# Fewer gathers up front, then one gather and one store in turn on GpSimd's queue

### What is the reference?

```python
x = L0_attn_x                                   # (32, 256, 128) fp32: 8192 tokens of 128
qkv = einsum('bnd,ed->bne', x, W_qkv)           # W_qkv (384, 128)
attn = softmax((q * 128**-0.5) @ k.T, axis=-1)  # for each of the 32 batches
x = layernorm(x + attn @ v)
# MoE: 8 experts, each token goes to its best 2 of softmax(x @ gate_w.T)
h = silu(x_sorted @ w1[e]) * (x_sorted @ w3[e]) # w1, w3 (8, 128, 256)
y = h @ w2[e]                                   # w2 (8, 256, 128)
out = layernorm(x + sum over the two experts of score * y)
```

### What does the change do?

The first batch of gathers is 32 blocks and not 40. In the loop each round (two values of f) issues, twice, one gather if blocks are left to fetch and one store if a finished block is left; before, a round issued three gathers, or, once all blocks were fetched, up to three stores. With `SINGLES` = 58, the gathers of the loop now lie in the rounds f=0 to f=30 (before: f=0 to f=14), two in each, and the stores start at f=2 (before: f=16), two in each. The code after the loop is the same.

```diff
-    FIRST_GATHERS = 40
+    FIRST_GATHERS = 32
...
             for f in range(0, SINGLES, 2):
 
                 deviation2(f, 2)
-                if fetched < BLOCKS:
-                    for n in range(fetched, min(fetched + 3, BLOCKS)):
-                        gather(n)
-                    fetched = min(fetched + 3, BLOCKS)
-                else:
-                    for n in range(sent, min(sent + 3, f)):
-                        scatter_out(n)
-                    sent = min(sent + 3, f)
+                for _ in range(2):
+                    if fetched < BLOCKS:
+                        gather(fetched)
+                        fetched += 1
+                    if sent < f:
+                        scatter_out(sent)
+                        sent += 1
             for n in range(sent, SINGLES - 1):
                 scatter_out(n)
```

### What does the profiler show before the change?

One profiled execution on the slowest core, in us unless ns is written; L12 is line 12 of the kernel. 1 busy time (PEld: TensorE's weight loads), 2 busy tenths in 40 slices (PEclk: granted clock), 3 DMA queues, 4 the chain that ended last, 5 costly groups with the idle time before them and its releaser, 6 DMA issues.

```text
span 393.4 us, 9838 instructions
## 1 busy us (share of the span) xinstructions
PE 350.3 (89%) x2847; PEld 334.5 (85%) x2847; DVE 280.0 (71%) x1243; ACT 260.6 (66%) x685; POOL 199.8 (51%) x345
## 2 busy tenths in 40 slices
PE   6999999999999254799999999999999999999950
PEld 4898888888888243699999999999999999999940
DVE  2688888888889999455546777667776777777760
ACT  3677888888788322377777777777777777766610
POOL 4023322322322513777753666766666766555681
PEclk9999999999999855599999999999999999999985
DMA  7812222312300100222210111111111111100110
GB/s 224 223 43 80 75 67 60 98 55 71 96 31 28 60 28 8 59 57 58 58 52 17 37 36 45 38 35 36 40 36 37 35 42 35 35 22 23 35 34 13
DMA packets 25890, 21.27 MB, mean 54 GB/s; under 512 B 2920, under 2 KB 23792, under 8 KB 25840
## 3 DMA queue, kind: packets, MB, share of 16 engines
q1 hardware_dynamic: 21744, 12.00, 10.4%
q0 software_dynamic: 4096, 8.66, 7.5%
HBM read 12.00 MB, written 8.65 MB: 52 GB/s over the span
## 4 chain that ended last, share of the span: by engine, by line
PE 69%; DVE 15%; ACT 6%; POOL 3%; issue 3%; DMA 2%; DVEq 0%; SPq 0%; POOLq 0%
PE bank L770 34%; PE bank L779 16%; PE bank L670 5%; PE bank L691 4%; ACT prob L550 3%; DVE hid L833 3%; PE bank L662 3%; PE bank L656 2%; DVE nmax L819 2%; PE bank L680 2%; PE bank L763 2%; DVE stats L842 2%; POOL out_dram L496 2%; DMA rows_all<-rows,token 1%; DVE best L860 1%
## 5 line engine op out<-in xcount | busy, mean ns | idle before, releaser
L770 PE MATMUL bank<-xT_all,w_now 128*128 x1240 | 166.0, 278 | 1.0 <-ACT xT_all L606 0.8
L770 PEld LDWEIGHTS bank<-xT_all,w_now 128*128 128x128 f32 x1240 | 153.0, 194 | 1.5 <-issue 1.5
L616 ACT ACTIVATE w_now<-w 128x512 f32 x155 | 96.4, 624 | 20.5 <-DVE act_tab L1126 13.5
L611 ACT ACTIVATE act<-bank 128x256 f32<-128x256 f32 x155 | 59.4, 383 | 57.6 <-PE bank L770 56.5
L1146 DVE TENSOR_TENSOR gated<-act,bank 128x256 f32<-128x256 f32 x155 | 64.5, 416 | 43.0 <-ACT act L611 41.2
L779 PE MATMUL bank<-w2s,gated 128*128 x620 | 94.5, 275 | 0.1
L779 PEld LDWEIGHTS bank<-w2s,gated 128*128 128x128 f32 x620 | 81.5, 192 | 0.3 <-issue 0.3
L476 POOL DMA_INDIRECT rows_all<-rows,token x64 | 62.1, 971 | 30.4 <-issue 15.0
L1154 DVE SCALAR_TENSOR_TENSOR rows_all<-bank,rows_all 128x128 f32 x155 | 53.6, 346 | 27.3 <-issue 26.2
L496 POOL DMA_INDIRECT out_dram<-rows_all,token x64 | 63.9, 999 | 17.3 <-issue 11.3
L670 PE MATMUL bank<-xT,y 128*128 128x256 f32 x128 | 36.2, 407 | 4.5 <-ACT y L538 4.5
(11 more groups left out here) (143 smaller groups left out, 460.9 us busy)
## 6 DMA issues: line engine op xcount, KB each, us to landing
xin<-in_L_attn_x_dram SPq DMA_DIRECT2D x32, 128.0 KB, 2.2
rows<-rows_all SPq DMA_DIRECT2D x15, 272.0 KB, 2.7
w<-in_L_ffn_w_dram SPq DMA_DIRECT2D x2, 1024.0 KB, 7.7
w2s<-in_L_ffn_w_dram SPq DMA_DIRECT2D x2, 512.0 KB, 7.5
rows_all<-rows,token POOLq DMA_INDIRECT x64, 2.5
out_dram<-rows_all,token POOLq DMA_INDIRECT x64
rows<-rows_all SPq DMA_DIRECT2D x2, 136.0 KB, 1.9
w_in<-in_L_attn_W_qkv_dram SPq DMA_DIRECT2D x1, 192.0 KB
```

The lines of the kernel that those rows point to most:

```text
L611: act.activation(act1[:, item % 2], h_ps[item % 2][:, 0:HC * P], ACT.Silu).then_inc(act_ready, 1)
L616: act.activation(w_now[:, item % 4], w13_flat[:, bass.ds(expert, WE)], ACT.Copy).then_inc(w_placed, 1)
L770: ins = pe.matmul(h_ps[item % 2][:, c * P:(c + 1) * P], w_now[:, item % 4, c * P:(c + 1) * P], xT_flat[:, bass.ds(column, P)], start=True, ...
```

### What were the times without the change?

| what | value |
|---|---|
| median of three runs | 395.28 us |
| time of the profiled execution | 395.52 us |
| its span | 393.4 us |
| TensorE (PE) busy | 350.3 us, 89% |
| VectorE (DVE) busy | 280.0 us, 71% |
| ScalarE (ACT) busy | 260.6 us, 66% |
| GpSimd (POOL) busy | 199.8 us, 51% |
| gathers, L476 | 64, mean 971 ns |
| stores, L496 | 64, mean 999 ns |
| chain that ended last | PE 69%, DVE 15%, ACT 6%, POOL 3% |

### Did it help?

The edit cost 1.6% of the run time.

The changed kernel takes 401.44 us (median of four runs, 401.22 to 401.87) against 395.34 us before (median of four runs, one more than in the table of the kernel before). The ratio is 1.0158, with a 95% interval of 1.0135 to 1.018: slower by about 6.1 us. The profiled execution took 401.3 us, its span is 399.2 us.

The account below looks back on a forecast made before the run. The prediction took TensorE, busy throughout, to bound the kernel where the change acts. GpSimd's 7.0 us of lateness less 1.7 us hidden left 5.3 us lost on 395.3 us: forecast 400.7 us, range 398.4 to 402.6.

Parts of the forecast that it names:

- What bounds the stage: Where the change acts, TensorE is busy throughout at full clock; GpSimd has about 0.80 us left in a 5.58 us round.
- The main cause: Rounds f=2 to f=30: GpSimd issues four indirect DMAs, not three; its lateness stops VectorE at the normalisation, then TensorE.
- The size of a round's excess: GpSimd's rounds f=2 to f=30: 1.27 us for one more DMA against 0.80 free, about 0.47 each, 7.0 over 15.
- How much lateness costs nothing: At VectorE's normalisation 0.96 us is hidden; VectorE's idle times and TensorE's lead hide some 0.7 us more, 1.7 in all.
- The loss: TensorE, with no idle time to give back, loses the lateness that is not hidden: 7.0 - 1.7 = 5.3 us.
- The smaller first batch gains nothing: Ahead of the loop: 8 gathers fewer gain nothing, since GpSimd waited 6.88 us for the first statistics anyway.
- The last rounds are the same: After f=30 GpSimd has only two stores a round and catches up; the last stores are issued as before.

### Why was the prediction right, and where two of its terms missed?

- **What bounds the stage: right.** The prediction had TensorE full in the second stage and GpSimd with 0.80 us to spare in a round of 5.58 us (two blocks: two small operations, three indirect DMAs). In the kernel before TensorE was busy 12.00 of 12 us at a granted clock of 1.00. With three DMAs a round, gathers and stores in turn and a first batch of 40, the kernel took 394.9 us, as long as before (ratio 0.9994, 0.9983 to 1.0006).

- **The main cause: right, and shown.** For fifteen rounds GpSimd issues four indirect DMAs and not three, so its round takes 6.25 us (216.38 to 310.17 us for fifteen) while TensorE delivers one each 5.58 us. VectorE waits for the deviation of the layer norm that GpSimd makes (23.3 us in all, 3.3 before), and TensorE loses about 0.69 us a round behind it. With four gathers a round and no mixing the kernel took 397.34 us against 394.94. With eleven rounds of four in place of fifteen, by a first batch of 40, the second stage (from the first deviation to the last store's issue) lost 5.4 us, not 8.2. With the normalisation one step later, at GpSimd rounds nearly as long (6.18 us), 4.2 us instead of 8.2 were lost up to the last pair of blocks. That gathers and stores in turn disturb each other was not it: with three a round in turn no time was lost.

- **The size of a round's excess: too small.** The prediction took one more DMA of 0.97 us with its 0.30 us ahead, less 0.80 us free, 0.47 us a round and 7.0 us in all. It is 0.67 us a round, 10.1 us in all (93.79 us for fifteen rounds less 15 x 5.58). The sum took the other instructions as unchanged. In the full rounds the first DMA mostly takes 1.06 us, not about 1.01, and the others 0.97 to 1.02, not 0.94 to 0.97; mixing is 0.06 us of this (measured with three a round), and rounds of four gathers alone already take 6.14 us. Why the first DMA is longer is not shown.

- **How much lateness costs nothing: right.** The prediction had 1.7 us of GpSimd's lateness hidden before VectorE and TensorE stop. 10.1 us of lateness less the 8.2 us that the stage lost leaves 1.9.

- **The loss: 5.3 us forecast for the stage, 8.2 measured; yet the time was 401.44 us, against a forecast of 400.7.** That the total came so close is partly luck. With the 8.2 us alone the kernel would have taken 403.5 us, above the top of the forecast's range (402.6). Two stretches outside the stage, of which the prediction said nothing, gave back 2.4 us: in both traces of the changed kernel there is 0.7 to 0.8 us less ahead of the first deviation, and 1.7 us less behind the last store's issue, than in the one trace of the kernel before. The first goes with TensorE's granted clock. From 150 to 160 us TensorE worked little (3.07 of 10 us before, 2.91 after) at 0.50; from 160 to 170 us the mean was 0.71 before and 0.78 after, so by my estimate about 1.4 us more at 1.00 instead of 0.50, worth 0.7 us. Over all eight traces the first deviation starts from 210.15 us (clock 0.79 there) to 211.27 us (0.71), earlier where the clock is higher, but for one pair 0.05 us apart. Why the clock rises sooner in one than in another is not shown. The 1.7 us lie where no instruction and no packet of the kernel is recorded; their cause stays open, and so does whether they follow from the change of order.

- **The smaller first batch gains nothing: right.** Eight gathers fewer up front only lengthened GpSimd's wait for the first statistics, 16.22 us against 6.88. They came back as four more rounds that are too long: with the first batch of 40 the changed kernel took 399.41 us.

- **The last rounds are the same: right here, but for a reason that the prediction didn't weigh.** In both kernels no store is left over when the last rounds begin, at blocks 56 and 57. They had to be: in the kernel before GpSimd has no idle time there, and the variant with three DMAs a round and a first batch of 32, which left two stores over for them, took 398.9 us, although its mixed rounds cost nothing.

A page of the Trainium skill bears on how such rows are read: Perfetto Trace Analysis, "DMA Instruction — SWDGE (GPSIMD)", says that the profiler's end of such an instruction is when the descriptors are written, not when the data has moved. The trace agrees: in the changed kernel the last store's issue ends at 393.27 us, and from 393.75 to 394.25 us the DMA engines still move 131 GB/s. So the 1.0 us of a row is GpSimd's own time. The same page, under "DMA Optimizations", says that spreading DMAs over the engines that can issue them may help where writing descriptors is the limit; no run here shows what that would give.

### What carries over to other kernels?

Count an engine's in-order work per round of the loop against the pace of the engine that bounds it, not its share of busy time: GpSimd was busy 51% of the span before and after, yet one DMA more in a round of 5.58 us, of which 0.80 us were free, made it the limit. Lateness on such a side engine adds up from round to round; a fixed lead hides it once (1.9 us here), and every later microsecond was paid in full by the engine that had no idle time (TensorE, 0.69 us a round). And where the end of a kernel is set by that side engine, look at how much work a new order leaves over for the last rounds: with two stores left over, one round of a variant was 2.6 us longer, nearly as much as four rounds of four DMAs cost (2.8 us).

### What did the runs show that was not expected?

- A DMA's issue on GpSimd is not of fixed length. The first gather in a round took 1.00 to 1.01 us where VectorE was not waiting for the deviation just made, also in full rounds (1.00 us at 229.75 us with the later normalisation). Where VectorE was waiting and normalised at once, it took 1.06 to 1.07 us in 43 of 47 rounds over five traces. So the excess goes with VectorE's wait and not with a late deviation as such; what links them is not shown.
- The time from the last store's issue to the end of the span was 8.59 us in the kernel before, 8.59, 8.13, 7.73, 7.50 and 6.99 us in variants, and 6.90 us in both traces of the changed kernel. The packets end between 1.5 and 1.75 us after the start of that issue in all of them. A sum from a trace should stop at the last issue, and a difference of under 2 us between two kernels' times need not lie in their instructions. The granted clock can be part of it: in one group of runs, 12 executions of the kernel before took 393.90 to 394.96 us where the mean over the kernel was 0.948 or 0.949 (seven), and 395.63 to 396.09 us where it was 0.942 (five). In a second group of 12 it was 394.25 to 395.12 us at 0.948 or 0.949, and 395.21 to 395.88 us at 0.941 to 0.945. All eight of the changed kernel had 0.949 or 0.950.
